# A graph network layer on one core: the order of the late messages on VectorE, the place of the seeds on ScalarE, the order of loads, and block 0 of the messages as one transfer

### What is the reference?

```python
edge_feature = silu(edge_attr @ We1 + be1) @ We2 + be2       # 5000 x 512
msg = edge_feature * x[dst]                                  # gather rows of x
agg = segment_sum(msg, src, num_segments=10000)              # 10000 x 512
y   = x + (silu(agg @ Wn1 + bn1) @ Wn2 + bn2)
out = layernorm(x + y)                                       # no scale, no shift
```

### What does the change do?

- VectorE: in the last round (`m == ROUNDS - 1`) the base steps of tiles 1 to 3 are taken out from between the messages and stand after `low_late(2)` and `low_wn1(2)`, which change places; the scans of block 0 follow. ScalarE's base step of tile 2 in the last round moves behind the three `split_late` and the mask copies, and `split_late(1)` ahead of the mask copies.
- ScalarE: the seeds move. At the start those of tiles 0 and 1 come after the casts of We2 and between the first layer's activations; in the rounds, each comes one `hidden` earlier.
- SyncE: block 0 is loaded as one transfer with one semaphore, in place of four column groups with one semaphore each; block 1 is loaded ahead of the load of base unit 11 and the store of unit 8.
- GpSimd: the own rows of block 1 are gathered in the loop after a base step and no longer straight after those of block 0, and each later block's one block later.

The first two hunks, left out below, put `first_in` in the list of single semaphores and take out the list of four.

```diff
@@ -299,10 +298,8 @@
             def load_msgs(m):
                 if m == 0:
-                    for c in range(C):
-                        w = slice(P * c, P * c + P)
-                        sp.dma_start(msgs[:, 0, :, w], msg_rows[0:M, w].rearrange("(k p) h -> p k h", p=P)
-                                     ).then_inc(first_in[c], 16)
+                    sp.dma_start(msgs[:, 0, :, :], msg_rows[0:M, :].rearrange("(k p) h -> p k h", p=P)
+                                 ).then_inc(s["first_in"], 16)
                     return
                 if m >= 2:
@@ -380,13 +377,13 @@
                 sp.wait_ge(msg_out[b], messages_out(b))
             load_msgs(0)
-            sp.wait_ge(first_in[C - 1], 16)
-            base_step(SECOND)
-            store_plain(PROMPT)
+            sp.wait_ge(s["first_in"], 16)
             sp.wait_ge(s["late_out"], 16 * LATE_TILES)
             sp.wait_ge(s["wn1_low"], C // 2)
             sp.wait_ge(s["wn1_low_pool"], C // 2)
             load_msgs(1)
+            base_step(SECOND)
+            store_plain(PROMPT)
             sp.wait_ge(s["same_T_ready"], 1)
             sp.dma_start(same_rows[:].rearrange("(t p) -> t p", p=P), same_T[:, :]).then_inc(s["same_out"], 16)
@@ -540,7 +537,6 @@
             pool.wait_ge(s["own_ready"], 1)
             gather_own(0)
-            gather_own(1)
 
             def rstd_out(m, g):
@@ -567,8 +563,8 @@
                     rstd_out(m - 1, 0)
                 base_step(tick_of(m, 0, True))
-                if m + 2 < BLOCKS:
-                    gather_own(m + 2)
+                if m + 1 < BLOCKS:
+                    gather_own(m + 1)
                 base_step(tick_of(m, 1, True))
                 for j in range(J):
@@ -696,15 +692,17 @@
             act.wait_ge(s["we1_in"], 16)
             nc.scalar.activation(we1_hi[:, :], we1_raw, ACT.Copy).then_inc(s["we_hi"], 1)
-            act.wait_ge(s["be2_in"], 16)
-            put_be2(0)
-            put_be2(1)
             for c in range(2):
                 act.wait_ge(we2_in[c], 16)
                 nc.scalar.activation(we2_hi[:, c, :], we2_raw[:, c, :], ACT.Copy).then_inc(s["we_hi"], 1)
             act.wait_ge(s["be1_in"], 16)
-            for c in range(C):
-                hidden_high(0, c)
+            hidden_high(0, 0)
+            act.wait_ge(s["be2_in"], 16)
+            put_be2(0)
+            hidden_high(0, 1)
+            hidden_high(0, 2)
+            hidden_high(0, 3)
+            put_be2(1)
             for c in range(C):
                 hidden_silu(0, c)
@@ -726,34 +724,37 @@
                 if more:
                     hidden(m + 1, 0)
+                put_be2(tick_of(m, 3))
+                if more:
                     hidden(m + 1, 1)
                 if sort_slot(m, 1) is not None:
                     after_sort_slot(sort_slot(m, 1))
                 if m == ROUNDS - 2:
                     high_wn1(0)
                     high_wn1(1)
-                put_be2(tick_of(m, 3))
                 base_step(tick_of(m, 1))
                 if more:
                     hidden(m + 1, 2)
+                    put_be2(tick_of(m + 1, 0))
                     hidden(m + 1, 3)
                 if sort_slot(m, 2) is not None:
                     after_sort_slot(sort_slot(m, 2))
                 if m == ROUNDS - 1:
                     split_late(0)
-                put_be2(tick_of(m + 1, 0))
-                base_step(tick_of(m, 2))
+                if more:
+                    base_step(tick_of(m, 2))
                 if m == 0:
                     act.wait_ge(s["wn2_in"], 16)
                     for c in range(C):
                         nc.scalar.activation(wn2_hi[:, c, :], wn2_raw[:, c, :], ACT.Copy).then_inc(s["wn2_high"], 1)
                 if m == ROUNDS - 1:
+                    split_late(1)
                     copy_mask(0)
                     copy_mask(1)
                     act.wait_ge(s["same_T_mm"], 1)
                     nc.scalar.activation(same_T[:, :], same_T_bank(), ACT.Copy).then_inc(s["same_T_ready"], 1)
-                    split_late(1)
                     split_late(2)
+                    base_step(tick_of(m, 2))
                 if m == ROUNDS - 2:
                     high_wn1(2)
@@ -1039,7 +1040,7 @@
 
             def first_turned(c):
-                pe.wait_ge(first_in[c], 16)
+                pe.wait_ge(s["first_in"], 16)
                 for j in range(J):
                     mm = pe.matmul(turn_bank(0, c)[:, P * j:P * j + P], msgs[:, 0, j, P * c:P * c + P], ident[:, :],
@@ -1387,9 +1388,10 @@
                 if m == ROUNDS - 1:
                     late_tables()
-                if m == 0:
-                    edge_hots(2)
-                base_step(tick_of(m, 1))
+                else:
+                    if m == 0:
+                        edge_hots(2)
+                    base_step(tick_of(m, 1))
                 if m == 1:
                     dve.wait_ge(s["below_mm"], 1)
@@ -1427,7 +1430,8 @@
                     low_late(1)
                 message_step(m, 3)
-                base_step(tick_of(m, 3))
+                if more:
+                    base_step(tick_of(m, 3))
                 if m == 0:
                     edge_hots(4)
@@ -1442,8 +1446,10 @@
                     nc.vector.tensor_copy(vals[:, :, :].rearrange("p t v -> p v t"), low_high[:, :, :]
                                           ).then_inc(s["vals_ready"], 1)
+            low_wn1(2)
             low_late(2)
-            low_wn1(2)
+            for j in range(1, J):
+                base_step(tick_of(ROUNDS - 1, j))
 
             def scan(m, c):
                 n = C * m + c
```

More of the change, by code:

```diff
@@ L172, in gnn_kernel @@
             "base_added base_mean base_square base_stats base_aggr base_var_ready base_rstd_ready base_shift_ready base_rows "
-            "zeros_set zeros_out late_hot_ready late_below late_index_ready late_high late_low late_out wn1_low_pool "
+            "zeros_set zeros_out late_hot_ready late_below late_index_ready late_high late_low late_out first_in wn1_low_pool "
             "mask_mm mask_copied same_T_mm same_T_ready same_out t_mm scan_done agg_hi_ready agg_lo_ready u_mm u_hi_ready u_silu u_lo_ready "
@@ L183, in gnn_kernel @@
         base_in = [sem(f"base_in{b}") for b in range(RING)]
-        first_in = [sem(f"first_in{c}") for c in range(C)]
         we2_in = [sem(f"we2_in{c}") for c in range(C)]
```

### What does the profiler show before the change?

One profiled execution on the slowest core, in us unless ns is written; L12 is line 12 of the kernel. 1 busy time (PEld: TensorE's weight loads), 2 busy tenths in 40 slices (PEclk: granted clock), 3 DMA queues, 4 the chain that ended last, 5 costly groups with the idle time before them and its releaser, 6 DMA issues.

```text
span 453.5 us, 6535 instructions
## 1 busy us (share of the span) xinstructions
PE 421.1 (93%) x2076; PEld 339.2 (75%) x2076; DVE 359.1 (79%) x856; ACT 307.0 (68%) x561; POOL 284.4 (63%) x261
## 2 busy tenths in 40 slices
PE   6989999999999998687999999999999999999960
PEld 4767878888887786565888888888888888878850
DVE  2996789889999967666869797979889797968470
ACT  4653667978967897444495858586776868685720
POOL 6858368788888885372037475757574747462660
PEclk9999999999999999898999999999999999999995
DMA  7685679889999998599279858484846444211110
GB/s 231 181 302 157 145 217 247 224 301 333 274 334 304 368 284 243 173 304 359 104 215 400 291 160 269 150 269 151 269 152 226 148 152 133 88 73 58 49 75 37
DMA packets 47224, 95.79 MB, mean 211 GB/s; under 512 B 16769, under 2 KB 21121, under 8 KB 44374
## 3 DMA queue, kind: packets, MB, share of 16 engines
q1 hardware_dynamic: 19668, 50.59, 33.5%
q0 software_dynamic: 27104, 44.77, 31.9%
q10 hardware_dynamic: 418, 0.02, 0.1%
HBM read 59.00 MB, written 42.02 MB: 223 GB/s over the span
## 4 chain that ended last, share of the span: by engine, by line
PE 65%; DMA 15%; DVE 12%; issue 2%; ACT 2%; POOL 1%; SPq 0%; POOLq 0%; DVEq 0%
DMA out_rows<-base 8%; PE y_bank L1055 7%; PE y_bank L1060 7%; PE y_bank L1056 7%; PE z_bank L1088 5%; PE z_bank L1089 5%; PE z_bank L1093 5%; PE s_bank L1030 4%; DMA msgs<-msg_rows 4%; PE z_bank L865 3%; PE z_bank L866 3%; PE z_bank L875 3%; PE s_bank L1088 2%; PE s_bank L1093 2%; PE s_bank L1089 2%
## 5 line engine op out<-in xcount | busy, mean ns | idle before, releaser
L1131 DVE TENSOR_TENSOR act_lo<-silu,act_hi 128x500 fp32r<-128x500 f32 (+2 forms) x80 | 53.1, 678 | 43.4 <-ACT silu L781 36.8
L865 PE MATMUL z_bank<-we_lo,act_hi 128*125 128x512 f32 x160 | 65.3, 408 | 6.3 <-ACT z_bank L629 3.8
L436 POOL DMA_INDIRECT rows<-in_x,dst_int x40 | 54.1, 1352 | 15.3 <-issue 11.2
L866 PE MATMUL z_bank<-we_hi,act_hi 128*125 128x512 f32 x160 | 63.0, 394 | 0.0
L769 ACT ACTIVATE act_hi<-agg_T 128x512 fp32r<-128x512 f32 (+1 forms) x40 | 24.9, 623 | 55.5 <-DVE agg_T L1458 55.5
L678 ACT ACTIVATE base<-base,base_shift,base_rstd 128x512 f32<-128x512 f32 (+1 forms) x79 | 59.8, 812 | 3.9 <-DVE base_shift L1252 3.9
L476 POOL DMA_INDIRECT msg_rows<-rows,pos_int x37 | 48.2, 1304 | 20.6 <-issue 14.8
L1055 PE MATMUL y_bank<-act_hi,wn_lo 128*128 128x512 f32 (+1 forms) x152 | 59.3, 390 | 0.4 <-ACT silu L781 0.4
L1056 PE MATMUL y_bank<-act_hi,wn_hi 128*128 128x512 f32 (+1 forms) x152 | 59.0, 388 | 0.0
L503 POOL TENSOR_TENSOR base_rstd<-base_var,minus_half 128x4 f32<-128x4 f32 x20 | 25.7, 1285 | 49.3 <-DVE base_var L1247 49.1
L493 POOL DMA_INDIRECT rows<-in_x,own_index x40 | 42.0, 1050 | 17.2 <-issue 10.2
(11 more groups left out here) (216 smaller groups left out, 1048.4 us busy)
## 6 DMA issues: line engine op xcount, KB each, us to landing
base<-in_x SPq DMA_DIRECT2D x19, 1024.0 KB, 8.2
out_rows<-base SPq DMA_DIRECT2D x11, 1024.0 KB, 11.2
msgs<-msg_rows SPq DMA_DIRECT2D x8, 1024.0 KB, 8.4
attr<-in_edge_attr SPq DMA_DIRECT2D x10, 250.0 KB, 8.3
base<-in_L_gnn_We SPq DMA_DIRECT2D x4, 256.0 KB, 6.6
base<-in_L_gnn_Wn SPq DMA_DIRECT2D x1, 1024.0 KB, 5.5
msg_rows<-squares SPq DMA_DIRECT2D x1, 1024.0 KB, 5.5
msgs<-in_L_gnn_Wn SPq DMA_DIRECT2D x1, 1024.0 KB, 12.8
```

What stands on the lines that cost most here:

```text
L436: pool.indirect_dma_start(out=rows[0:RP, xd_slot(m), j, :], out_offset=None, in_=x, in_offset=bass.IndirectOffsetOnAxis(ap=dst_int[:, J * ...
L865: pe.matmul(bank, hi[:, k, :], we2_lo[:, k, :], start=False, stop=False, skip_group_check=True)
L866: pe.matmul(bank, hi[:, k, :], we2_hi[:, k, :], start=False, stop=False, skip_group_check=True)
L1131: nc.vector.tensor_tensor(target, whole, high.bitcast(F32), ALU.subtract).then_inc(s[name], 1)
```

### How long did it take before?

| | before |
|---|---|
| time, median of 3 runs | 454.34 us (453.39 to 458.2) |
| the profiled execution: its own time | 455.25 us |
| the profiled execution: its span in the trace | 453.5 us |
| granted TensorE clock, mean | 0.979 |
| busy TensorE | 421.1 us, 93% of the span |
| busy VectorE | 359.1 us, 79% |
| busy ScalarE | 307.0 us, 68% |
| busy GpSimd | 284.4 us, 63% |
| TensorE busy in the stretch 100 to 170 us | 68.58 of 70 us |
| TensorE busy in the stretch 182 to 190 us | 4.57 of 8 us |
| TensorE busy in the stretch 190 to 213 us | 18.80 of 23 us |
| TensorE busy in the stretch 240 to 420 us | 180.00 of 180 us |

### Faster or slower?

The edit saved 1.1% of the run time.

With the change the kernel takes 449.52 us (median of 6, 448.79 to 451.39) where the kernel before, run beside it, takes 454.41 us (453.39 to 458.20): 4.9 us less, a ratio of 0.9889 with a 95% interval of 0.9862 to 0.9916.

A forecast was written before the change was run, and what follows sets the result against it. TensorE was taken to bound both halves, so gains come from the start or hand-over: 1 + 2.6 + 0.5, about 4 us, and with earlier seeds 4.6 us, from 454.3 to 449.7 us; range 446 to 454.

The forecast's parts named there:

- a little for earlier seeds: In the rounds, seeds that come earlier in each round add a little, taking the sum from about 4 to 4.6 us.
- The term of 2.6 us for block 1: At the hand-over, block 1's load goes ahead of a base load and a store, so TensorE's 2.62 us wait goes.
- ahead of both it should land before TensorE asks: At the hand-over, block 1's load, put before the base load and store, lands in time, removing TensorE's 2.62 us wait.
- The term of 1 us for the late messages: At the hand-over, late tiles begin some 3.4 us earlier; about 1 us is gained, the rest waits on block 0's transfer.
- The term of 0.5 us for the start: At the start, moving two seeds behind the We2 casts saves about 1 us, half counted since the scatters' landing hides part.
- The strongest way to be slower: At the hand-over, block 0's single transfer takes 16 us beside the gathers; first turn at about 202, giving 459 us.

### Why was the prediction right?

The time (449.7 us forecast, 449.52 measured) and the place, the hand-over between the halves, were right. The forecast took 4.6 us off: 2.6 for a wait on block 1 that goes, 1 for the late messages, 0.5 for the start, and a little for earlier seeds. Its largest term was right. Two others were wrong, and two effects of 1.4 and some 1.6 us, one for and one against, were not in the sum. That the total came out within 0.2 us is luck.

**The main cause.** In the kernel before, TensorE stood 2.62 us for block 1's messages and ran its next matmuls at a lower clock (a granted 0.83 of full on the mean from 212 to 222 us, part of it at 1.2 GHz, the lower of the clock's two levels; the first eight turning matmuls took 1.97 us in place of 1.03). Between the two turnings of block 1 lay 7.8 us before (213.07 to 220.86) and 6.4 after (205.88 to 212.24), so in these traces the wait cost some 4 us: 2.62 and 1.4. The wait arose because block 1's 1 MB shared the DMA with a base load and a store of 1 MB each issued ahead of it and with 1 MB of gathers for block 2: with all of them it was used 16 to 17 us after its issue, with either taken away 12.4 to 14.2. Either alone, in the kernel before, brought most of the gain: block 1's load moved ahead took 452.03 us and the gathers moved later 451.68, against 455.45 beside them (3.4 and 3.8 us by the medians, 3.0 each by the ratio). With both put back in the changed kernel it took 453.52 us, and in the trace, of its longest execution, TensorE waited 3.77 us for block 1 again.

**The term of 2.6 us for block 1** stood. Its step "ahead of both it should land before TensorE asks" was borne out: with the load moved alone in the kernel before, the wait was gone. What the prediction missed is that this move was not needed. With the loads' order put back alone the time stayed at 449.52 us, since the gathers, which the prediction counted only as a hazard to block 0, already made room. The lower clock after the wait, some 1.4 us, was not in the sum either.

**The bill that the sum left out** is base unit 11. Its load, now behind block 1, holds VectorE 3.73 us, and TensorE then takes 19.1 us from the second turning of block 1 to block 2 (212.24 to 231.34) where it took 17.5 before (220.86 to 238.37). All traces agree: 17.5 to 17.6 us in the five kernels with unit 11's load ahead of block 1, 18.1 to 19.6 in the six with it behind. The lead, 8.6 us at that second turning, is 7.0 at block 2 and 6.2 from block 3 on. Moving block 1 ahead thus both saves and costs, which fits that putting this order back alone cost nothing.

**The term of 1 us for the late messages** failed at one step. The prediction held that TensorE would begin the late tiles some 3.4 us sooner and end them near 191, that block 0's load would still go out near 186 and take 7 to 8 us, and that TensorE would wait for it until 193.5. The late tiles began 2.9 us sooner and ended near 190, and block 0 was used 7.1 us after its issue. But the load went out at 182.81, so that block 0 was turned at 189.95, all but without a wait. That moment follows the landing of the last regular scatter, which SyncE waits for. From that scatter's start to the load's issue went 10.2 us before and 6.2 after; over all traces it was 8.5 to 10.9 us in the four kernels with the base steps between the messages and 6.2 to 8.3 in the seven with the messages first. So the order of the messages seems to move it, against the prediction; why is open.

Yet this lead of 4.6 us at block 0 is not what the end shows. The late messages first, alone, took 454.85 us, 0.4 less than the kernel before beside it (455.29), because the lead ran into block 1's landing. With the late messages alone put back the time rose to 451.08, 1.6 us more by the medians, or 0.7 when each is set against the kernel before beside it, and the two intervals overlap. Nor is a lead of this size due to the messages alone: with only the gathers moved, one execution turned block 0 at 189.83 in the old order of the messages.

**The term of 0.5 us for the start** was not found as such. The first message came 1.93 us sooner (17.47 to 15.54), the last regular one 0.66 us later (174.95 to 175.61). Between 100 and 170 us the DMA engines were busy 97% of the time in both traces, and VectorE stood 2.06 us for a base load ahead of 168.43, as it had stood 2.69 ahead of 169.14 before; that the DMA is what took the lead is not tried. With all seeds put back alone, those of the start and those in the rounds, the time was 450.48 us, 1.0 us more by the medians, but with the same ratio of 0.9889.

**The strongest way to be slower**, block 0's single transfer taking 16 us beside the gathers, did not come: it was used 7.1 us after its issue, and at most 8.2 us in the other traces of the single transfer. As four groups again, the kernel took 450.21 us: an effect of the form of this transfer was not found.

On the sharing, the Trainium skill, page "DMA: Bandwidth & Descriptors", section "Issuing engines are not separate DMA queues", says that transfers started by different engines run on the same 16 DMA engines and interleave. The traces agree: GpSimd's gathers, beside 2 MB from SyncE, are the difference between 16 to 17 us and about 14 us for SyncE's block 1.

What stays open: the sizes of the small parts. Their intervals are some 1.3 us wide to either side or more, and each trace is one execution. Why the scatters land sooner with the messages first, and how much of the gain hangs on it, was read from the traces and not tried by itself. Some of the traces are not of typical executions: with block 1's load alone moved ahead the trace is of 454.13 us (median 452.03), with the gathers alone moved later of 448.49 (median 451.68).

### What carries over to other kernels?

When an engine is made to start sooner, look for the next transfer that it must wait for: here, with the late messages first alone, TensorE came to block 1 some 2.2 us sooner, and all of it went into a longer wait there and a longer stretch at the lower clock. Before a gain is booked to one of several parts, put parts back in pairs as well as singly; two parts that take away the same wait can each look worthless when put back alone. When a load is moved ahead, look at what now stands behind it. For a transfer that the critical engine will wait for, count all that is in flight beside it, whichever engine issued it, and move what is not needed soon, such as rows gathered two blocks ahead.

### What was not expected?

- A lead in the first half did not survive it: 1.93 us at the first message were gone by 175 us, in a stretch where the DMA engines were 97% busy and TensorE 97 to 98%.
- TensorE began the late tiles at 187.22 us in the kernel before, at 184.90 with block 1's load alone moved and at 184.13 with the gathers alone moved, although neither part acts before that point. The waits ahead of it were 3.43, 1.32 and 0.72 us. A difference of 3 us there, between two single traces, thus needs no cause in the code. With the late messages first the wait was absent in all seven traces, so that it goes is the messages' doing; its length of 3.43 us was that one execution's.
- A wait of 2.62 us cost about 4 us, because some matmuls after it ran at a lower clock. After waits for block 1 of 0.75 and 1.86 us, in two of the other kernels, the granted clock from 212 to 222 us was 1.00; with those of 3.77 and 4.07 us it was 0.83 and 0.71.
